# The bf16 parts of the row maxima move from DVE to POOL, and the parts of the third LoRA factor are made earlier

## The edit

DVE keeps only the joining of the maxima (`join`); the bf16 cast and the subtraction (`cut`) go to POOL, at unit `u == BANK // P`, which is 4, for the next group. The maxima have two buffers, used in turn, and the transposed maxima two places. In the opening, ACT makes the high parts of the third LoRA factor right after those of the second, and DVE its low part at step 0.5 rather than 1.

```diff
-        self.rowmax = place_small("rowmax", [P, plan.NS])
+        self.rowmax = [place_small(f"rowmax{n}", [P, plan.NS]) for n in range(2)]
...
-        if n == 0 and g:
-            dve.wait_ge(self.m_parts, g)
+        scores, to = self.psum[:, bank, self.columns(n)], self.rowmax[g % 2][:, column:column + 1]
+        if n == 0 and g > 1:
+            dve.wait_ge(self.m_parts, g - 1)
...
+    def join(self, dve, g, released):
+
+        plan, rowmax = self.plan, self.rowmax[g % 2]
+        last = rowmax[:, 0:plan.RMAX].rearrange("p (h t) -> p h t", h=HPG)[:, :, QT // 2:QT]
         dve.wait_ge(self.sm_free, released)
+        self.nc.vector.tensor_tensor(last, last, rowmax[:, plan.RMAX:plan.NS].rearrange("p (h t) -> p h t", h=HPG),
+                                     ALU.max).then_inc(self.m_step, 1)
+
+    def cut(self, pool, g):
+
+        nc, rowmax = self.nc, self.rowmax[g % 2]
+        pool.wait_ge(self.mT_ps, g)
+        pool.wait_ge(self.m_step, 2 * g + 1)
+        nc.gpsimd.tensor_copy(self.mparts[:, 0, :], rowmax[:, 0:self.plan.RMAX]).then_inc(self.m_step, 1)
+        pool.wait_ge(self.m_step, 2 * g + 2)
+        nc.gpsimd.tensor_tensor(self.mparts[:, 1, :], rowmax[:, 0:self.plan.RMAX], self.mparts[:, 0, :],
                                 ALU.subtract).then_inc(self.m_parts, 1)
...
+            if (t, at) == (NGROUP - 1, MAXIMA_T_AT - 1):
+                maxima.cut(pool, 0)
...
         merge.stack_a_high(act, 1)
+        merge.stack_a_high(act, 2)
...
-            if (t, at) == (0, 1):
-                merge.stack_a_high(act, 2)
...
-                        maxima.cut(dve, 0, plan.NS)
+                        maxima.join(dve, 0, plan.NS)
...
+            if (t, at) == (0, 0.5):
+                merge.stack_a_low(dve, 2)
...
-            if (t, at) == (0, 1):
-                merge.stack_a_low(dve, 2)
...
                 if 0 < g <= QC + 1 and u == QT:
                     heads.add_sine(pool, PROJECTED, g - 1)
                     heads.lower_parts(pool, (QC + 1) * PROJECTED + g - 1)
+                if u == BANK // P and g + 1 < NKV:
+                    maxima.cut(pool, g + 1)
...
-                            maxima.cut(dve, g + a, plan.after["span", g + a, b])
+                            maxima.join(dve, g + a, plan.after["span", g + a, b])
```

More of the change, by code:

```diff
@@ L759, in __init__ @@
         self.ident = place_small("ident_bf", [P, P], BF16)
-        self.rowmax = place_small("rowmax", [P, plan.NS])
+        self.rowmax = [place_small(f"rowmax{n}", [P, plan.NS]) for n in range(2)]
         self.mparts = place_small("rowmax_parts", [P, MPART, plan.RMAX], BF16)
-        self.mT = place_small("rowmax_T", [MPART * plan.RMAX, P], BF16)
+        self.mT = [place(f"rowmax_T{n}", [MPART * plan.RMAX, P], BF16, at) for n, at in enumerate((38 * KB, 67 * KB + 256))]
         self.head_in = [sem(f"qk_in_head{hh}") for hh in range(HPG)]
@@ L798, in load_rows @@
         sp.dma_start(self.q[g % SLOTS][SROWS:MROWS, :, :].rearrange("p h t -> p (h t)"),
-                     self.mT[:]).then_inc(self.m_rows, 16)
+                     self.mT[g > 0][:]).then_inc(self.m_rows, 16)
     def constants(self, pool):
@@ L832, in reduce @@
         column, _, _, k0, keys = plan.spans[n]
-        scores, to = self.psum[:, bank, self.columns(n)], self.rowmax[:, column:column + 1]
-        if n == 0 and g:
-            dve.wait_ge(self.m_parts, g)
+        scores, to = self.psum[:, bank, self.columns(n)], self.rowmax[g % 2][:, column:column + 1]
+        if n == 0 and g > 1:
+            dve.wait_ge(self.m_parts, g - 1)
         if (g, n) == (0, 0):
@@ L849, in reduce @@
                                                 op0=ALU.add, op1=ALU.max, accum_out=to).then_inc(self.sm_free, 1)
-    def cut(self, dve, g, released):
-        nc, plan = self.nc, self.plan
-        last = self.rowmax[:, 0:plan.RMAX].rearrange("p (h t) -> p h t", h=HPG)[:, :, QT // 2:QT]
+    def join(self, dve, g, released):
+        plan, rowmax = self.plan, self.rowmax[g % 2]
+        last = rowmax[:, 0:plan.RMAX].rearrange("p (h t) -> p h t", h=HPG)[:, :, QT // 2:QT]
         dve.wait_ge(self.sm_free, released)
[L856 to L861, removed]
+        self.nc.vector.tensor_tensor(last, last, rowmax[:, plan.RMAX:plan.NS].rearrange("p (h t) -> p h t", h=HPG),
[7 more added lines that the diff above has]
+        nc.gpsimd.tensor_tensor(self.mparts[:, 1, :], rowmax[:, 0:self.plan.RMAX], self.mparts[:, 0, :],
                                 ALU.subtract).then_inc(self.m_parts, 1)
@@ L875, in copy @@
         act.wait_ge(self.m_rows, 16 * g)
-        self.nc.scalar.copy(self.mT[:], self.turned(bank)).then_inc(self.st_free, 1)
+        self.nc.scalar.copy(self.mT[g > 0][:], self.turned(bank)).then_inc(self.st_free, 1)
 class FirstLayer:
```

## What the kernel has to compute

```python
def _matmul_lora(x, w, a, b, scale=1.0):
    out = jnp.einsum('bsd,hd->bsh', x, w)
    return out + jnp.einsum('bsr,hr->bsh', jnp.einsum('bsd,rd->bsr', x, a), b) * scale

def ffn(x):                                  # 512 -> 1376 -> 512
    gate = _matmul_lora(x, gate_w, gate_a, gate_b)
    up = _matmul_lora(x, up_w, up_a, up_b)
    return _matmul_lora(jax.nn.silu(gate) * up, down_w, down_a, down_b)

def attention(x):                            # 32 query heads, 8 key heads, 16 columns each
    q, k, v = heads(x @ Wq.T), heads(x @ Wk.T), heads(x @ Wv.T)
    q = q * cos + _rotate_half(q) * sin
    k = k * cos + _rotate_half(k) * sin
    scores = jnp.einsum('bhgtd,bhkd->bhgtk', group(q), k) / math.sqrt(16)
    attn = jax.nn.softmax(jnp.where(causal, scores, finfo.min), axis=-1)
    return jnp.einsum('bhgtk,bhkd->bhgtd', attn, v).reshape(b, t, 512) @ Wo.T

x = x + 0.5 * ffn(_layernorm(x))
x = x + attention(_layernorm(x))
x = x + 0.5 * ffn(_layernorm(x))
```

## The kernel as it stood

| | before |
|---|---|
| time, median of 3 runs (lowest to highest) | 1357.65 us (1356.95 to 1357.89) |
| the profiled execution's own time | 1355.36 us |
| its span | 1353.3 us |
| PE busy over the span | 1324.0 us (98%) |
| DVE, ACT, POOL busy over the span | 747.2, 518.7, 287.0 us |
| 500 to 527 us (the first attention group): PE, DVE busy | 24.57, 25.61 of 27 us |
| 555 to 583 us (about one later group): PE, DVE, ACT, POOL busy | 28.00, 24.49, 20.77, 10.77 of 28 us |

### Its profile

How to read it: one execution, slowest core, us unless ns; L and a number is a source line. 1 busy time by engine, 2 the same in 40 slices (tenths; PEclk the granted TensorE clock), 3 DMA queues, 4 the chain that set the end, 5 groups by cost and what they waited for, 6 DMA issues and landing times.

```text
span 1353.3 us, 19574 instructions
## 1 busy us (share of the span) xinstructions
PE 1324.0 (98%) x7017; PEld 876.9 (65%) x7017; DVE 747.2 (55%) x1954; ACT 518.7 (38%) x992; POOL 287.0 (21%) x315
## 2 busy tenths in 40 slices
PE   5999999999999999999999999999999999999999
PEld 4788888888887653333333333334778888788886
DVE  6442634434356778888899999984622322322212
ACT  4322222212212135777777777776211211112111
POOL 1111142133124111333322122112011111111111
PEclk9899999999999999999999999999999999999999
DMA  6120113244013411432335344346660010200100
GB/s 213 63 76 36 62 30 115 93 190 144 1 49 83 101 39 27 72 56 53 56 58 74 73 126 67 56 117 209 210 220 0 35 60 0 93 1 0 62 1 31
DMA packets 95648, 103.28 MB, mean 76 GB/s; under 512 B 50640, under 2 KB 58832, under 8 KB 94784
## 3 DMA queue, kind: packets, MB, share of 16 engines
q1 hardware_dynamic: 92112, 101.68, 27.8%
q10 hardware_dynamic: 3440, 0.36, 0.2%
HBM read 67.08 MB, written 34.41 MB: 75 GB/s over the span
## 4 chain that ended last, share of the span: by engine, by line
PE 90%; DVE 6%; issue 3%; ACT 0%; DMA 0%; POOL 0%; POOLq 0%; DVEq 0%; ACTq 0%
PE psum L1869 18%; PE psum L1209 18%; PE psum L1185 9%; PE psum L1843 9%; PE psum L1753 9%; PE psum L1732 8%; PE psum L826 8%; PE psum L463 4%; PE psum L1467 3%; DVE masked_scores L847 2%; PE psum L340 1%; DVE rowmax L841 1%; PE psum L475 1%; PE psum L254 1%; PE psum L244 1%
## 5 line engine op out<-in xcount | busy, mean ns | idle before, releaser
L1902 ACT ACTIVATE probs<-psum 128x512 f32<-128x512 f32 (+1 forms) x608 | 304.6, 585 | 84.6 <-PE psum L1732 81.5
L847 DVE CUSTOM_DVE_ANT_0 masked_scores<-psum,mask 128x128 bf16<-128x128 f32 (+3 forms) x512 | 231.7, 483 | 37.8 <-PE psum L826 34.4
L826 PE MATMUL psum<-k_stack,q_stack 96*128 96x512 bf16 (+3 forms) x768 | 227.7, 328 | 4.9 <-DVE rowmax L847 2.2
L1732 PE MATMUL psum<-q_stack,k_stack 98*128 98x512 bf16 (+1 forms) x608 | 219.5, 371 | 0.3 <-ACT probs L1902 0.3
L841 DVE TENSOR_REDUCE rowmax<-psum 128x1 f32<-128x512 f32 x256 | 175.5, 686 | 5.7 <-PE psum L826 4.9
L1753 PE MATMUL psum<-probs,v_ones 128*32 128x512 f32 (+3 forms) x1536 | 150.6, 494 | 0.9 <-DMA v_ones<-values 0.5
L1686 POOL TENSOR_SCALAR_AFFINE_SELECT probs<-probs 128x512 f32<-128x512 f32 x128 | 82.0, 641 | 312.0 <-ACT probs L1902 312.0
L2075 DVE SCALAR_TENSOR_TENSOR ffn_hid<-ffn_hid,psum 128x512 f32<-128x512 f32 (+1 forms) x44 | 30.2, 686 | 188.0 <-ACT ffn_hid L1936 188.0
L1732 PEld LDWEIGHTS psum<-q_stack,k_stack 98*128 98x128 bf16 x608 | 56.9, 97 | 114.9 <-ACT probs L1902 81.6
L826 PEld LDWEIGHTS psum<-k_stack,q_stack 96*128 96x128 bf16 x768 | 72.2, 98 | 89.6 <-issue 18.6
L1692 POOL TENSOR_TENSOR ffn_hidL<-ffn_hid,ffn_hidH 128x512 fp32r<-128x512 f32 (+1 forms) x44 | 56.8, 1292 | 336.6 <-ACT ffn_hidH L1942 336.6
(11 more groups left out here) (157 smaller groups left out, 2570.5 us busy)
## 6 DMA issues: line engine op xcount, KB each, us to landing
q_stack<-q_parts SPq DMA_DIRECT2D x90, 128.0 KB, 4.5
q_parts<-parts SPq DMA_DIRECT2D x48, 128.0 KB, 1.8
ffn_x<-L_attn_x SPq DMA_DIRECT2D x4, 1024.0 KB, 6.1
ffn_res<-L_attn_x SPq DMA_DIRECT2D x4, 1024.0 KB, 8.4
x<-ffn_res SPq DMA_DIRECT2D x16, 256.0 KB, 2.1
context<-ctx_out SPq DMA_DIRECT2D x64, 64.0 KB, 2.6
o_res<-x SPq DMA_DIRECT2D x4, 1024.0 KB, 6.5
ctx_sb<-context SPq DMA_DIRECT2D x16, 256.0 KB, 6.6
```

Of the source, the lines that this page charges most:

```text
L826: self.nc.tensor.matmul(self.psum[:, bank, self.columns(n)], self.q[g % SLOTS][0:SROWS, hh, P * qt:P * qt + P], self.k[g % SLOTS][0:SROWS, ...
L847: self.nc.vector.tensor_tensor_reduce(out=self.unused[:, n % plan.SRING, 0:keys], in0=scores, in1=self.mask[:, BANK - keys:BANK], scale=1. ...
L1732: nc.tensor.matmul(st_tile(g, n), k[slot][0:MROWS, P * kt:P * kt + P], q[slot][0:MROWS, hh:hh + together, q0:q0 + w], start=True, stop=Tru ...
L1902: nc.scalar.activation(probs_tile(g, u)[:, hh:hh + together, 0:units[u][2]], st_tile(g, a), ACT.Exp, scale=DH ** -0.5).then_inc(st_free, 1)
```

## Timing with the edit

The edit cost 1.9% of the run time.

| | before | after |
|---|---|---|
| time, median of 5 runs (lowest to highest) | 1357.33 us (1356.95 to 1357.89) | 1383.41 us (1382.1 to 1384.95) |
| ratio to before, 95% interval | | 1.0194 (1.0183 to 1.0205) |
| span of the profiled execution | 1353.3 us | 1380.4 us |
| PE waiting for ACT's exponentials, whole span | 0.3 us | 19.0 us |
| 555 to 720 us: PE busy, granted clock | | 148.11 of 165 us, 0.92 |

A forecast was written before the change was run, and what follows sets the result against it. PE, with no idle time through most of attention, was taken to bound the kernel. 1357.65 + 18 + 1 (holds) + 4 (clock) - 3 (gains in the opening and on DVE) = about 1378 us, between 1367 and 1388.

The forecast's parts named there:

- The main cause: Attention groups 1 to 5: POOL's cut, waiting for DVE's join ahead of the sine, holds ACT, then PE; slower at 0.90.
- The size of the hold: PE idle behind the late sine: 4.5 us in each of groups 2 to 5, 18 in all, about 1 in group 1.
- The clock: Lower granted clock after PE's attention stalls: 2 to 3 us more each, up to 12 in all, a third counted.
- The opening: Third factor's low part comes before PE needs it, ending a 2.22 us idle: gain 2 us, perhaps 3.
- The gain on DVE: First attention groups, where DVE sets the pace: two operations taken off DVE gain about 0.6 us.

## Afterwards

### Why the prediction was right in its main cause, and where its terms missed

The prediction said 1378 us, between 1367 and 1388; the time was 1383.41 us.

**The main cause.** POOL works in a fixed order, and the change put the cut of the maxima (the bf16 cast and the subtraction) at unit 4, ahead of the sine of the query chunk at unit 8. The cut waits for DVE's join, which comes after the time at which the sine used to run; so in each of groups 1 to 5 the sine waited for something it does not need, ACT waited for the sine with its exponentials behind, and PE for the exponentials. This was predicted, and the runs show it from two sides. With the cut moved behind the sine and the first subtraction, and all else as changed, the kernel took 1349.0 us against 1356.5 for the kernel before on the same chip. With the kernel before and that one wait added, and no work moved, it took 1376.9 us. Of the 27 us by which the profiled span grew, some 15 are the hold along this chain and some 12 the slower clock behind it.

**The size of the hold.** Predicted were 4.5 us of idle PE in each of groups 2 to 5 and about 1 us in group 1. Measured were 4.2 us and 1.8 us, 18.7 in all. Working the chain out from the rows, from join to cut, sine, sum, first part, exponential and score matmul, was right to some tenths of a microsecond at each link: the cut took 0.5 us where 0.7 was allowed, and ACT was held 4.64 us where about 5 was forecast. One link was right by luck: a join of 0.57 us at 580.12 and a cut of 0.7 us put the sine at 581.4 and not at the 581.0 of the prediction. From the start of the join to the sine it took 0.81 us, near the 0.88 us that 581.0 means, because the cut was shorter and the join took 0.17 us with POOL idle.

What the hold cost is less than PE's idle time. With the clock kept up, by a repeated matmul as told next, the steps between DVE's joins grew by 14.9 us in groups 2 to 5, and by 0.65 us in group 1 of the changed kernel: 15.6 us for the 19 us of the sum. Some of the difference is probably the gain on DVE (below), which the same steps hold; this is not shown.

**The clock.** This is the term that was mis-sized. The prediction took from the opening (idle for 2.22 us, then a granted clock of 0.50) that the stalls might each cost 2 to 3 us more, up to 12 in all, and counted a third of that, 4 us; it named no row for the 2 to 3 us. It happened after every one of the four long stalls and cost some 12 us in the profiled execution: with PE made to repeat a matmul through the wait, which keeps the clock at 1.00 and leaves the wait as it is, the steps between DVE's joins grew by 14.9 us in all rather than 27.2, and the time was 1373.8 us. So the price of some 3 us a stall was near on average, and the weight of a third was the error: a clock that had fallen in the opening deserved more. Nor was the cost even, by these steps 1.5 us in each of groups 2 and 3 and 4.6 us in each of groups 4 and 5: in the changed kernel groups 2 and 3 had about 3.4 us at the low clock, groups 4 and 5 about 10 us. Why it stayed low longer there was not tested.

**The opening.** The prediction gave 2 to 3 us. The step that failed is that PE's idle of 2.22 us would end and the rest follow. The idle did end, but then PE waited at the next merge for DVE's low part of the weights, 1.74 us instead of 0.55, the clock fell as before, and in the trace 0.8 us were left. With the opening alone changed, the kernel took 1355.35 us against 1356.54, a difference within the noise.

**The gain on DVE.** Here the reading of the profile failed. The prediction said that unloading DVE buys little because PE has no idle time through most of attention, and gave it 0.6 us in the first groups. There it was near: the step from the join of group 0 to that of group 1 fell by 0.5 us. In the later groups the stalls hide the gain in the changed kernel. With the cut moved behind the sine, each of groups 2 to 5 became 0.67 us shorter, about what the cast and the subtraction take with their gaps. PE showed 28.00 of 28 us busy there, but its weight loads waited for DVE's row maxima, up to 0.57 us at a time, and those waits went away (5.1 to 0.5 us in 110 us). That they are the reason is read from the trace; no run took the work off DVE and changed nothing else. The Trainium skill, in Perfetto Trace Analysis, section Identifying the Most-Contended Engine, says that the busy share of matmuls is not a good measure of how close TensorE is to roofline. This case's trace agrees: a stretch that was 100% busy became 2.3% shorter (28.5 of 29.17 us).

So the sum came 5 us low, and it was that near because its errors partly cancelled. In the profiled executions the clock cost 12.3 us rather than 4 and the opening gave 0.8 us rather than 2 to 3; the other way, the hold cost 15.6 us rather than 19.

### What to carry to other kernels

Before work moves to an engine with idle time, look at what stands behind it in that engine's order, and when what it waits for is ready: an early place in the order of an idle engine is not a free one if the wait ends late. Here the same change lost 26 us with that work ahead of the sine and gained 7.5 us with it behind. Where a stall of PE is expected, add the price of the slow clock behind it, and where PE looks fully busy, look at the waits of its weight loads before calling another engine's time free.

### What the runs showed of the hardware

PE's clock fell to 0.50 after idle stretches of 4.2 us (four in the changed kernel) and 3.7 us (four in the kernel with the wait alone), every time. After shorter ones it went both ways. In the opening it fell within 1 us after an idle of 2.22 us, but in another execution of the same opening (the kernel with the wait alone) it was still at 1.00 for 2 us after an idle of 2.24 us, and fell only at the end of a second idle, of 1.19 us. After the 1.80 us in group 1 it stayed at 1.00 in the changed kernel and fell in the kernel with the repeated matmul, which does the same work up to there. So the length of an idle of about 2 us did not decide it by itself here. Repeating a matmul whose result is not changed by it kept the clock up and made the kernel 9.6 us faster.

DVE's join, 128x16 elements, took 0.17 us in the changed kernel, where POOL was idle, and 0.57 us in groups 2 to 5 of the kernel before, where it started (580.12 in group 2) during POOL's subtraction and ended with it:

```profile
579.49 1.16 POOL L533 TENSOR_TENSOR q_rope<-q_rope,parts 128x512 f32<-128x512 f32 x1 [1.21 <-ACT parts L569]
```

In group 1 it took 0.76 us and ended at 551.40, with POOL's sum (551.36). The Trainium skill, in SBUF — State Buffer, section Terms, says that DVE and GpSimd share a port pair which one of them holds for a full instruction while the other is blocked; these rows agree with that.
